# Multiplying x by M with Strassen's seven products over pairs of 128 tokens

## The edit

With x in pairs of 128-token blocks (tokens 1 and 2) and M in quarters B11, B12, B21, B22 (512 rows by 512 columns), each pair is computed by seven products in place of eight. The four differences T1 to T4 of M's quarters are made once, in the M stage, by VectorE and GpSimd, and split by ScalarE and VectorE. For each pair GpSimd makes four sums S1 to S4 of x's quarters, which are split too. x is now the weights and M moves. P1 is copied out of PSUM by ScalarE and added to three output quarters by GpSimd, P6 and P7 by VectorE, and the remaining products accumulate in the same banks. x and bias come in from a second load of x in token order. The features of the next pair stand in one run of 32 at the end of a pair. The M stage has another order of blocks, and its readers also keep raw quarters for the differences. The diff's core (`diff` and `direct` hold M's parts, `x_op` x's):

```diff
+LEFT = {"P1": "A11", "P2": "A12", "P3": "S4", "P4": "A22", "P5": "S1", "P6": "S2", "P7": "S3"}
+RIGHT = {"P1": B11, "P2": B21, "P3": B22, "P4": "T4", "P5": "T1", "P6": "T2", "P7": "T3"}
...
+        s_raw = {"S1": x_raw["A21"], "S2": x_raw["A11"], "S3": s3_raw, "S4": x_raw["A12"]}
...
         def _(sp):
...
+            for q in range(-1, PAIRS):
+                if q >= 1:
+                    store(q - 1, 12, q)
+                if 0 <= q < PAIRS - 1:
+                    if q >= 1:
+                        sp.wait_ge(stored[(q + 1) % 2], 64 * ((q + 1) // 2))
+                    load_nat(q + 1)
+                    sp.wait_ge(x_lo_done["S4"], q + 1)
+                    load_x("A12", q + 1)
+                if q + 2 < PAIRS and q + 2 > 0:
+                    sp.wait_ge(x_lo_done["A22"], q + 2)
+                    sp.wait_ge(s_summed["S1"], q + 2)
+                    load_x("A22", q + 2)
+                    sp.wait_ge(x_lo_done["S2"], q + 2)
+                    sp.wait_ge(s_summed["S4"], q + 2)
+                    load_x("A11", q + 2)
...
         def _(act):
...
+            hi_t(3, "T3", "T2", "T4")
+            act.wait_ge(t_lo_done, t_done("T4", 3))
+            hi_x("A21", 0)
+            hi_x("A22", 0)
...
+            for q in range(PAIRS):
+                part_of_h(1, q)
+                act.wait_ge(product_done["P1"], q + 1)
...
+                nc.scalar.activation(p1_copy[:, :], ps[:, 3 * (q % 2), :], ACT.Copy).then_inc(p1_copied, 1)
+                act.wait_ge(gap_ready, q + 1)
                 nc.scalar.activation(expo[:, :], gap[:, :], ACT.Exp).then_inc(expo_ready, 1)
...
+                    hi_x("A11", q + 1)
+                    hi_x("A21", q + 1)
+                    hi_x("A22", q + 1)
+                hi_x("S4", q)
+                act.wait_ge(g_turned, q + 1)
...
+                nc.scalar.activation(g_hi[:, :], ps[:, T_BANK, 0:3 * P], ACT.Copy).then_inc(g_hi_done, 1)
+                if q + 1 < PAIRS:
+                    hi_x("A12", q + 1)
+                    hi_x("S2", q + 1)
+                    hi_x("S3", q + 1)
+                    hi_x("S1", q + 1)
+                    part_of_h(0, q + 1)
...
         def _(pool):
...
+            t2_t4(3)
+            sums(0)
+            with_bias(0)
+            for q in range(PAIRS):
+                add_p1(q)
+                if q + 1 < PAIRS:
+                    sums(q + 1)
+                    with_bias(q + 1)
...
         def _(dve):
...
+            sum_of_h(0, 0)
+            for q in range(PAIRS):
+                sum_of_h(1, q)
+                gate(q)
+                dve.wait_ge(product_done["P6"], q + 1)
+                dve.wait_ge(with_p1[12], q + 1)
+                add_bank(q, 12, 1, with_p6)
+                if q + 1 < PAIRS:
+                    lo_x("A11", q + 1)
+                    lo_x("A21", q + 1)
+                    lo_x("A22", q + 1)
+                lo_x("S4", q)
+                dve.wait_ge(g_hi_done, q + 1)
+                nc.vector.tensor_tensor(g_lo[:, :], ps[:, T_BANK, 0:3 * P], g_hi[:, :].bitcast(f32), sub)\
                   .then_inc(g_lo_done, 1)
+                if q + 1 < PAIRS:
+                    lo_x("A12", q + 1)
+                dve.wait_ge(product_done["P7"], q + 1)
+                dve.wait_ge(with_p1[22], q + 1)
+                add_bank(q, 22, 1, with_p7)
+                if q + 1 < PAIRS:
+                    lo_x("S2", q + 1)
+                    lo_x("S3", q + 1)
...
+                add_bank(q, 22, 2, c_done[22])
+                if q + 1 < PAIRS:
+                    lo_x("S1", q + 1)
...
+                add_bank(q, 11, 0, c_done[11])
...
+                add_bank(q, 21, 1, c_done[21])
+                if q + 1 < PAIRS:
+                    sum_of_h(0, q + 1)
...
+                add_bank(q, 12, 2, c_done[12])
...
         def _(pe):
...
+            def product(q, name, bank, first, steps):
+                x, dst = op_of(LEFT[name], q), ps[:, 3 * (q % 2) + bank, :]
+                pe.wait_ge(x_lo_done[LEFT[name]], q + 1)
+                n = 0
+                for terms in (((1, 0), (0, 1)), ((0, 0),)):
+                    for c in range(KH):
+                        for i, j in terms:
+                            ins = nc.tensor.matmul(dst, x[:, i, c, :], right(RIGHT[name], c, j),
+                                                   start=(first and n == 0), stop=(n == 3 * KH - 1),
...
+            pe.wait_ge(aw_lo_done, 2)
+            for _ in h_steps(0):
+                pass
+            for q in range(PAIRS):
...
+                product(q, "P1", 0, True, none)
...
+                product(q, "P6", 1, True, none)
+                pe.wait_ge(p1_copied, q + 1)
+                product(q, "P2", 0, False, none)
+                pe.wait_ge(gh_diff_ready, q + 1)
+                for g in range(3):
+                    ins = nc.tensor.transpose(ps[:, T_BANK, g * P:(g + 1) * P], gh[:, g, :], ident[:, :])
                 ins.then_inc(g_turned, 1)
+                pe.wait_ge(with_p6, q + 1)
+                product(q, "P7", 1, False, none)
...
+                product(q, "P5", 2, True, none)
+                low_rank(q, 1, 1, 2, rank22, none)
+                pe.wait_ge(with_p7, q + 1)
+                product(q, "P4", 1, False, none)
+                low_rank(q, 0, 0, 0, rank11, none)
+                low_rank(q, 1, 0, 1, rank21, none)
+                pe.wait_ge(c_done[22], q + 1)
+                product(q, "P3", 2, False, none)
+                low_rank(q, 2, 1, 2, rank12, none)
+                for _ in steps:
+                    pass
```

More of the change, by code:

```diff
@@ L16 @@
 KD = D // P
+KH = KD // 2
 E, R = 8, 16
@@ new lines, with what_block @@
+W_ROWS = [0, 4, 1, 5, 2, 6, 3, 8, 7]
+W_SLOT = [0, 1, 2, 0, 1, 0, 1, 0, 1]
+FT_BANK = [4, 5, 6, 7, 1, 2, 3, 4, 5, 6, 7, 1, 4, 5, 6, 7]
+BLOCKS = [(0, 0), (1, 0), (2, 0), (0, 1), (1, 1), (2, 1), (3, 0), (3, 1), (4, 0), (4, 1), (5, 0), (5, 1),
+          (6, 0), (6, 1), (7, 0), (8, 0), (8, 1), (7, 1)]
+M_BANK = [0, 2, 1, 3, 4, 5] + [n % 6 for n in range(6, len(BLOCKS))]
+B11, B21, B22, BF = "B11", "B21", "B22", "BF"
+B12 = "B12"
+def what_block(n):
+    j, h = BLOCKS[n]
+    d = W_ROWS[j]
+    if d == KD:
+        return BF, h
+    return (((B11, B12), (B21, B22))[d // KH][h], d % KH)
@@ new lines, in dve_reads_to, with t_done @@
+def dve_reads_to(n):
+    return DVE_AFTER[what_block(n), DVE_READS[what_block(n)[0]][-1]]
+T_ORDER = ("T1", "T3", "T2", "T4")
+def t_done(name, p):
+    return len(T_ORDER) * p + T_ORDER.index(name) + 1
+A_KINDS = ("A11", "A12", "A21", "A22")
+S_KINDS = ("S1", "S2", "S3", "S4")
+PRODUCTS = ("P1", "P2", "P3", "P4", "P5", "P6", "P7")
+LEFT = {"P1": "A11", "P2": "A12", "P3": "S4", "P4": "A22", "P5": "S1", "P6": "S2", "P7": "S3"}
+RIGHT = {"P1": B11, "P2": B21, "P3": B22, "P4": "T4", "P5": "T1", "P6": "T2", "P7": "T3"}
@@ new lines, in adaln_ffn @@
+        x_nat = at("x_nat", 128, [P, 2, SUBS, D])
+        p1_copy = at("p1_copy", 156, [P, HALF])
+        g_lo = at("g_lo", 158, [P, 3 * P], f32r)
+        w_hi = [at(f"w{j}_hi", 160 + 8 * j, [P, KD, P], f32r) for j in range(3)]
+        w_lo = [at(f"w{j}_lo", 164 + 8 * j, [P, KD, P], f32r) for j in range(3)]
+        X_AT = {"A22b": 160, "S2": 164, "A11": 168, "A12": 172, "A21": 176, "A22a": 180,
+                "S1": 144, "S3": 148, "S4": 152}
+        x_op = {k: at(f"x_{k}", kb, [P, 2, KH, P], f32r) for k, kb in X_AT.items()}
@@ L122, in adaln_ffn @@
         bf_loaded = [sem(f"bf_loaded{h}") for h in range(NH)]
[L123 to L126, removed]
+        coef_loaded, wr_loaded = sem("coef_loaded"), sem("wr_loaded")
+        ids_loaded, bias_loaded = sem("ids_loaded"), sem("bias_loaded")
+        x_loaded = {k: sem(f"x_loaded_{k}") for k in A_KINDS}
+        nat_loaded = [sem(f"nat_loaded{b}") for b in range(2)]
+        stored = [sem(f"stored{b}") for b in range(2)]
@@ L221, in store @@
[L221 to L231, removed]
@@ new lines, in load_nat, with store @@
+            def load_nat(q):
+                for s in range(SUBS):
+                    sp.dma_start(x_nat[:, q % 2, s, :], xn[SUBS * q + s]).then_inc(nat_loaded[q % 2], 16)
+            def store(q, n, made):
+                s, h = n // 10 - 1, n % 10 - 1
+                sp.wait_ge(c_done[n], made)
+                sp.dma_start(out[SUBS * q + s, :, halves[h]], x_nat[:, q % 2, s, halves[h]]).then_inc(stored[q % 2], 16)
+            sp.wait_ge(w_lo_done, 8)
+            load_x("A11", 0)
+            load_x("A12", 0)
@@ new lines, in _ @@
+            sp.wait_ge(w_lo_done, 9)
+            load_x("A21", 0)
+            load_x("A22", 0)
+            sp.wait_ge(m_product, 16)
+            sp.dma_start(bias_row[:, :], bias.partition_broadcast(P)).then_inc(bias_loaded, 16)
+            sp.wait_ge(m_product, 18)
+            load_nat(0)
+            for q in range(-1, PAIRS):
[14 more added lines that the diff above has]
+                    load_x("A11", q + 2)
+                if q >= 0:
+                    store(q, 22, q + 1)
```

(186 more changed lines are left out.)

569 lines of the change are left out of this document (322 added, 247 removed).

## What the kernel has to compute

```python
base   = x @ W.T
logits = x @ Wr.T + LANG_BIAS * onehot(lang)
gates  = top2_softmax(logits)                      # over 8 experts
y      = base + 2 * sum_e gates[e] * (x @ A[e].T) @ B[e].T
out    = x + y @ Wf.T + bias + y @ (lora_B * coef * lora_A).T
```

## Where the time went without the edit

| | |
|---|---|
| time, median of 3 | 351.65 us |
| profiled execution: span (its own time was not recorded apart) | 349.9 us |
| TensorE busy | 343.9 us (98%) |
| VectorE, ScalarE, GpSimd busy | 82.1 us, 57.0 us, 117.7 us |
| granted TensorE clock in the 40 slices | 9 tenths or more in all |
| chain that ended last | PE 97%, DMA 1% |
| store of 256 KB, issue to landing | 2.0 us (median of 32) |

### Profiler output for the unedited kernel

How to read it: one execution, slowest core, us unless ns; L and a number is a source line. 1 busy time by engine, 2 the same in 40 slices (tenths; PEclk the granted TensorE clock), 3 DMA queues, 4 the chain that set the end, 5 groups by cost and what they waited for, 6 DMA issues and landing times.

```text
span 349.9 us, 4211 instructions
## 1 busy us (share of the span) xinstructions
PE 343.9 (98%) x1632; PEld 289.0 (83%) x1632; DVE 82.1 (23%) x203; ACT 57.0 (16%) x90; POOL 117.7 (34%) x77
## 2 busy tenths in 40 slices
PE   6999999999999999999999999999999999999996
PEld 5788888888888898888898888889888889888884
DVE  2964411011011105031013230110503101323010
ACT  3664312113032100500000130000050000000000
POOL 0679452023216800069410019820005951000400
PEclk9999999999999999999999999999999999999999
DMA  7686315003105200031060021025003100002101
GB/s 219 255 253 188 111 63 180 0 2 120 60 1 160 80 0 2 0 121 63 30 233 39 0 98 54 30 84 216 0 0 120 60 30 30 0 0 84 66 30 60
DMA packets 10675, 27.46 MB, mean 78 GB/s; under 512 B 1704, under 2 KB 1704, under 8 KB 10664
## 3 DMA queue, kind: packets, MB, share of 16 engines
q1 hardware_dynamic: 10664, 27.31, 22.6%
HBM read 18.92 MB, written 8.39 MB: 78 GB/s over the span
## 4 chain that ended last, share of the span: by engine, by line
PE 97%; DMA 1%; SPq 0%; DVE 0%; ACT 0%; issue 0%
PE ps L648 51%; PE ps L590 9%; PE ps L592 9%; PE ps L586 9%; PE ps L634 5%; PE ps L636 2%; PE ps L663 2%; PE ps L664 2%; PE ps L665 2%; PE ps L564 1%; PE ps L566 1%; PE ps L568 1%; DMA coef<-in_lora_weights 1%; PE ps L658 0%; DVE stage L544 0%; ACT m_hi L248 0%
## 5 line engine op out<-in xcount | busy, mean ns | idle before, releaser
L648 PE MATMUL ps<-fx_hi,m_lo 128*128 128x512 f32 x256 | 101.1, 395 | 0.0
L648 PE MATMUL ps<-fx_lo,m_hi 128*128 128x512 f32 x256 | 100.9, 394 | 0.0
L382 POOL TENSOR_TENSOR stage<-fx_hi,fx_lo 128x512 f32<-128x512 f32 x32 | 40.5, 1288 | 142.5 <-DMA out_t<-stage 141.8
L648 PE MATMUL ps<-fx_hi,m_hi 128*128 128x512 f32 x256 | 68.8, 393 | 0.0
L336 POOL TENSOR_TENSOR fx_lo<-raw,fx_hi 128x1024 fp32r<-128x1024 f32 (+1 forms) x28 | 53.7, 1942 | 27.9 <-ACT fx_hi L275 17.6
L590 PE MATMUL ps<-fx_lo,w_hi 128*128 128x512 f32 x144 | 56.1, 390 | 0.0
L586 PE MATMUL ps<-fx_hi,w_lo 128*128 128x512 f32 x144 | 56.0, 389 | 0.0
L648 PEld LDWEIGHTS ps<-fx_hi,m_lo 128*128 128x128 f32 x256 | 48.1, 188 | 8.8
L648 PEld LDWEIGHTS ps<-fx_hi,m_hi 128*128 128x128 f32 x256 | 48.1, 188 | 8.7
L648 PEld LDWEIGHTS ps<-fx_lo,m_hi 128*128 128x128 f32 x256 | 48.1, 188 | 8.6
L544 DVE SCALAR_TENSOR_TENSOR stage<-ps,bias_col,stage 128x512 f32<-128x512 f32 x32 | 23.2, 752 | 105.3 <-PE ps L665 105.3
(11 more groups left out here) (65 smaller groups left out, 205.0 us busy)
## 6 DMA issues: line engine op xcount, KB each, us to landing
raw<-in_x SPq DMA_DIRECT2D x16, 512.0 KB, 3.7
out_t<-stage SPq DMA_DIRECT2D x32, 256.0 KB, 2.0
raw<-in_w_blocks SPq DMA_DIRECT2D x9, 512.0 KB, 3.3
raw<-in_ffn_w SPq DMA_DIRECT2D x8, 512.0 KB, 4.2
stage<-in_lora_a SPq DMA_DIRECT2D x2, 256.0 KB, 4.4
stage<-in_lora_b SPq DMA_DIRECT2D x2, 256.0 KB, 4.7
raw<-in_a SPq DMA_DIRECT2D x1, 512.0 KB, 3.8
wr_raw<-in_wr SPq DMA_DIRECT2D x1, 32.0 KB, 3.6
```

What stands on the lines that cost most here:

```text
L382: nc.gpsimd.tensor_tensor(stage[:, ob % STAGES, :], fx_hi[:, par, ob, :].bitcast(f32), fx_lo[:, par, ob, :].bitcast(f32), ALU.add).then_in ...
L648: nc.tensor.matmul(dst, m[:, c, cols], fx[:, par, c, :], start=(i == 0), stop=False)
```

## Timing with the edit

Run time went up by 6.5%.

The changed kernel takes 374.62 us (median of 4 runs, 373.4 to 375.43) against 351.66 us, 1.065 times the time before (95% interval 1.0627 to 1.0676). The prediction was 341 us. The profiled execution spans 371.6 us.

What follows compares the result with a forecast made beforehand. TensorE was taken to bound both stages, so its own instructions and new waits count: 351.7 - 20.4 + 5.6 + 5 = 341.9 us, taken as 341 us since waits may overlap; 8 in 10 between 333 and 350 us.

Steps and rivals of the forecast that it cites:

- 10.6 us of new waits: Second stage: 5.6 us before P4 over seven pairs, plus about 5 us at the start of the stage.
- Seven products save TensorE 20.4 us net: Second stage: 96 fewer wide matmuls save 21.3 us, eight more transposes give back about 0.9 us; net 20.4 us.
- The 25.3 us forecast for a pair: Second stage, one pair on TensorE: 96 wide matmuls at 0.222 us, 32 narrow at 0.114 us, plus 0.35 us.
- The gates take about 6 us and hide behind P1, P6 and P2: Each pair: gates' chain about 6 us, covered by 8.0 us of P1, P6 and P2, except in pair 0.
- VectorE's subtractions take 0.81 us: Low parts on VectorE: 0.81 us for a subtraction, read from the kernel before, used in the wait for A12.
- The load of A12 delays P4 by 0.8 us: A12's load waits for S4's low part; P4 starts 0.8 us late in seven pairs, 5.6 us in all.
- The start of the stage costs 5 us: Second stage's start: A21 and A22 wait for T4, and pair 0's gates come late; about 5 us together.
- The prediction's own case for slower: P7 and P4 wait 1.6 us each in every pair as VectorE's in-order queue runs later: 362 us; slower had 0.08.
- The place of the features' run: Rival from the experiments: the run's place alone exposes the gates; moving it would bring 1 to 2 us a pair; no chance given.

## Review

### Why the prediction was wrong

The forecast was 341 us, from 20.4 us saved on TensorE and 10.6 us of new waits; measured were 374.6 us. **The main cause: GpSimd's adds of the bias and of P1 hold up the VectorE instructions with two inputs in SBUF that meet them, and so the chain of gates and splits (high and low parts) that TensorE waits for. With those adds left out the changed kernel took 345.0 us, 29.6 us less.** The prediction put this term at nothing: it carried VectorE's durations over from the kernel before, those of the gates from a stretch in which GpSimd did nothing.

- *Seven products save TensorE 20.4 us net.* Right. In a version that does the adds elsewhere and whose pairs no longer wait, a pair took 26.4 us, of which 0.45 us were two added bias matmuls; that leaves 25.95 us. Taking the changed kernel's excess over 25.95 us a pair off its span (the sum at the end of this list) leaves 328.1 us, by this estimate 21.8 us under the span before. The 25.3 us forecast for a pair was a little short, since its 0.222 us for a matmul divided 20.00 us by 90: two of the 90 had begun before the stretch, and consecutive ones start 0.227 us apart.
- *The gates take about 6 us and hide behind P1, P6 and P2.* This step failed first. The 5.9 us were read where GpSimd stood idle (the row below; its busy time is the fifth, 0.00). In the changed kernel GpSimd's three adds of P1 begin in the midst of the gates, and four instructions of 0.16 to 0.17 us took 1.0 to 1.2 us each, one behind each add and one behind the sum that follows. The gates took 9.3 us, and TensorE stood idle for 1.5 us before the transposes in pairs 1 to 6. Three adds that nobody waits for, put at the same place in a version without GpSimd's adds, cost 10.7 us; three fills at that place cost nothing that shows (343.3 against 342.8 us). So it is neither GpSimd's time nor its results, but its reading.

```profile
124.00:140.00 16.00, 16.00 (x89) 13.91 (x88) 5.42 (x27) 1.06 (x4) 0.00 (x0) 1.00 0.01 1
```

- *VectorE's subtractions take 0.81 us.* Wrong by a factor of 2 to 3.5 for the sums' parts: they took 1.76 and 2.88 us on the mean behind GpSimd's sums and bias adds, and 0.73 us for the parts of x itself, which seldom met them. The trace before held a warning that was not followed: VectorE's comparison of 128x128 took 2.46 us, up to the end of a GpSimd instruction (0.29 us in the changed kernel), and one form of its subtractions 0.69 us once and 1.69 us beside GpSimd.

```profile
38.19 2.39 POOL L336 TENSOR_TENSOR aw<-raw,aw 128x1024 fp32r<-128x1024 f32 x1 [2.08 <-ACT aw L293]
38.27 2.46 DVE L458 TENSOR_TENSOR lang<-rank,ids_rank 128x128 f32<-128x128 f32 x1
```

- *The load of A12 delays P4 by 0.8 us.* The place was right, the size was not: S4's low part took 1.8 us behind one of GpSimd's sums, 1 us more than forecast, and the load of A12 waits for it. In pairs 1 to 6 TensorE stood idle for 1.6 to 1.7 us before P4 and another 0.4 us before P3. With the adds of the bias and of P1 left out it was 0.8 to 1.0 us before P4, near the forecast, and nothing before P3.
- *The start of the stage costs 5 us.* It cost 14.1 us: 4.2 us in the features (2.4 us of wait, the rest at the lower clock) and 9.9 us in pair 0, whose gates came 7.5 us late: its subtractions stood behind a sum and the bias adds, and the gates behind the adds of P1. With these adds left out pair 0 did not wait for its gates, and the start cost 7.8 us; the 2.4 us stayed.
- *The sum.* Over 25.95 us a pair: start and pair 0, 14.1 us; six pairs at 30.7 us, 28.4 us; the last pair about 1 us; 43.5 us where 10.6 us were forecast. Without the two kinds of adds the same sum is 14.8 us (7.8 us at the start and 7.0 us in the pairs), not far from the forecast. How the adds' share divides between those of the bias and those of P1 no run shows. The prediction's own case for slower, VectorE's in-order queue running later, was the right kind of event, but it had 8%, no cause, and only 362 us.

The Trainium skill has this rule in "SBUF — State Buffer", section "Who interferes with whom": a VectorE instruction with two SBUF inputs contends with a GpSimd instruction that reads SBUF, not with one that only writes it, and whichever comes second waits for the whole of the first. This case agrees on each part: two inputs in SBUF, 1.2 us in place of 0.17; one input out of PSUM, 0.68 us throughout; beside fills, 0.18 us; and a sum of GpSimd's that began inside a VectorE subtraction took 1.61 us in place of 1.29.

The place of the features' run is not the cause: with the adds left out and the run where it was, the waits for the gates went, and in the version that does the adds elsewhere moving it ahead of P3 gave 0.8 us, within the interval. The same move made the changed kernel 13.5 us slower, but some 12 us of that lie in matmuls at a lower granted clock behind the waits. The version with those adds done by TensorE and VectorE out of PSUM, and an earlier start, took 340.2 us, 0.968 of the kernel before, and computes the whole output: the seven products are worth their while once most of GpSimd's reading is taken out of VectorE's way.

### What to carry to other kernels

When work goes to GpSimd beside a busy VectorE, count as one resource the time in which GpSimd reads SBUF and the time of VectorE's instructions with two SBUF inputs, and reckon, as the worst case, with one whole GpSimd instruction more for each such VectorE instruction on a critical chain, however small. Look for it in durations, not in idle time: one form of instruction with means of 0.7, 1.8 and 2.9 us is the sign. Durations read where the other engine rests may not be summed for a stage where it works; reading one operand out of PSUM, or folding an add into a matmul, takes the instruction out of the contest. And read the granted clock before a slower run is put down to its edit: in the run with the features moved ahead of P3 an added wait of 0.65 us came, in four of six pairs, before matmuls that lost 1.4 to 1.6 us at the lower clock.

### What the runs showed of the hardware that was not expected

- A multiplication by a constant over two elements a partition (one SBUF input) stood still behind GpSimd's adds, too: 1.01 us, where the reciprocal of the same size beside it took 0.17 us. With fills in place of adds its mean was 0.33 us. The same section of the Trainium skill names such constant operations among those that may take the shared port; that the small ones here did is what the rows show.
- A matmul over 33 rows and the one after it started 0.43 and 0.33 us before their followers, where neighbours of 128 rows stand 0.227 us apart. Filled up to 128 rows with zeros a pair went from 27.2 to 26.4 us and the kernel from 348.7 to 342.8 us. The Trainium skill's "TensorEngine Tiling (Array Packing)", section "Key Properties", says that changing the tiling mode drains TensorE; the rows agree if 33 rows are another mode, which no run here shows.
- After the wait of 2.4 us the features of pair 0 in the changed kernel came 0.44 us a pair of matmuls, where later ones came 0.235 us. The granted clock there was 0.52, near the lower level of 1.2 GHz, and again 0.50 behind the wait of 7.5 us at the transposes (the rows below). Behind the waits of 1.5 us at the transposes of later pairs it stayed at 1.00 (171.40 to 177.00, profiled execution). With the features moved ahead of P3, where 0.65 us more of wait followed the transposes, it fell in four of the pairs 1 to 6.

```profile
121.50:125.00 3.50, 3.43 (x16) 3.43 (x17) 1.22 (x3) 0.59 (x2) 3.04 (x3) 0.52 0.19 44
141.00:145.00 4.00, 3.97 (x11) 3.20 (x12) 3.44 (x6) 0.49 (x1) 1.74 (x1) 0.50 0.04 8
```
